# A window-attention block on one core: cubes and norm sums moved from GpSimd to VectorE, and three places of the order changed

## The chip, the cores and the metric

The kernel runs on one core of a Trainium2 chip, in one launch. The metric is the device time in microseconds of that launch. Engines are TensorE (PE, with its weight loads as PEld), VectorE (DVE), ScalarE (ACT), GpSimd (POOL) and SyncE (SP), which here only issues DMAs.

## The reference

The input is x of shape (32, 64, 16, 16). In order:

- x = x + depthwise 3x3 conv (scale, bias); x = x + FFN(x), a 1x1 conv 64 to 128, ReLU, a 1x1 conv 128 to 64.
- x = x + windowed attention, in 7x7 windows (the 16x16 image is padded to 21x21, so 9 windows), 4 heads of 16.
- the depthwise conv and the FFN again, with other weights.

The part of the attention that matters here:

```
def _focus(t):
    n0 = jnp.linalg.norm(t, axis=-1, keepdims=True)
    tp = t ** FF                                       # FF = 3
    return tp / jnp.linalg.norm(tp, axis=-1, keepdims=True) * n0
...
q = (jax.nn.relu(q) + 1e-06) / sc
k = (jax.nn.relu(k) + 1e-06) / sc
q, k = (_focus(q), _focus(k))
z = 1.0 / (jnp.einsum('bic,bc->bi', q, k.sum(axis=1)) + 1e-06)
kv2 = jnp.einsum('bjc,bjd->bcd', k, v)
y = jnp.einsum('bic,bcd,bi->bid', q, kv2, z)
```

So for each token and for q and k there are the sum of squares over 64 channels (norm2), the cubes, the sum of their squares (norm6), and the factor sqrt(norm2 / norm6). A 5x5 conv of v inside each window is added to y before the output projection.

## The kernel before

The 32 images go in 8 groups g of four; all data is float32. A group has ten blocks ("slots") of 128 tokens, eight of them for the bands of 7 rows and two for the bottom rows. Each engine has one program, written out by hand, and the engines meet through semaphores that count groups. So the order of the work is each engine's own program order.

The first half (conv, FFN) of a unit m = 0 to 7 and the last half (m = 8 to 15, the same groups after attention) use the same functions: `conv(m)`, `ffn1(m)`, `ffn2(m)` on TensorE; `widened(m)` (L357, conv result to SBUF) and `hidden(m)` (L365, ReLU, two halves) on ScalarE; `residual(m)` (L770) on VectorE.

The main loop runs over rounds n = 2 to 8, written as g1 = n-1, g2 = n-2, c = n-5, with the conv two units ahead (n+2). On each engine a round is:

- TensorE (L711 to L728): `project_qk(g1)` (in rounds from 3 on; q and k scores of group g1 to PSUM banks 3 to 5), `turn_fm(c)`, `key_sum(g2)`, `conv(n+2)`, `project_v(g1)`, `project(c)`, `key_value(g2)`, `ffn1(n+2)`, `turn_q(g2)`, `ffn2(n+2)`, in rounds 4 and 8 also five pieces of the window conv, `attend(g2)`. `project` shares its bank, and `turn_fm` its own, with the FFN's hidden layer, so `ffn1` in rounds 5 to 8 waits for `attended` on VectorE (x3_ready, L511).
- VectorE (L950 to L969): `k_raw`, `q_t`, `k_t` (g1: scores plus position, ReLU, to SBUF; L791, L782, L797), `add_fm(c)`, `q_dot(g2)` (L831), `q_scale(g2)` (a reduce at L839 and four operations over 128x40 numbers, L845 to L848, each waiting for the one before through a semaphore), `q_final(g2)` (L857, L860; turn_q on TensorE waits for it), `attended(c)` (L877), `norm2(g1)` (L809), `norm6(g1)` (L813 to L815), `k_focus(g1)` (L828), `residual(n+2)`.
- ScalarE (L453 to L465): `squares(g1)` (L386), `widened(n+2)`, `take_v(g1)`, `sixth(g1)` (squares of the cubes, L392), `take_kv(g2)` (L409, four instructions), `hidden(n+2)`, `take_qt(g2)` (L400; attend waits for it), `ratio(g1)` (square root, L396; k_focus waits for it), the window-conv copies, `take_y(g2)`.
- GpSimd (L348 to L353): `cubes(g)` (L312: squares times t, 128x1280), `halves2(g)` (L320) and `halves6(g)` (L326), which add the upper 32 channels to the lower 32 of the squares and of the sixth powers, so that norm2 and norm6 reduce 32 numbers and not 64; then `mask_bot(g)` (six instructions, L344) and `mask_band(g)` (three, L334), the masked copies of v that `key_value(g)` reads. The masks of a group wait for its v and for the key_value of the group before.

Ahead of the loop there is a hand-written prologue: VectorE makes the scale `inv` from `scale`, then the scaled weights, the position term `pose` and ten small steps on `kpad` and `kpn` (L920 to L929; the focus of padding tokens, which are all alike), whose square root ScalarE takes at L440. `pad_sums` (L544) turns that into the padding's share of the key sum. SyncE loads `first` (small constants), the first images, and `weights` in two pieces.

Behind the loop come the last attention steps and the second half for the groups left; each x3 goes to DRAM and back in another layout (L263 to L278) before its conv.

```
def q_t(g):
    eng.wait_ge(qk_ps, g + 1)
    if g >= 2:
        eng.wait_ge(t3_ready, g - 1)
```

Of the kernel before, what the change touches and what calls it, by code (L numbers as in the profile page):

```python
# [31 lines left out]
         ("f0b1", 1), ("f0b2", 1), ("f1b1", 1), ("f1b2", 1), ("dwcb", 1), ("projb", 1), ("scale", C)]  # L32
WEIGHTS = [("w1_0", 128), ("f0s1", 128), ("w2_0", C), ("f0s2", C), ("wqk", 128), ("wv", C),
           ("postok", 2 * C), ("pos", C), ("proj", 128), ("w1_1", 128), ("f1s1", 128), ("w2_1", C), ("f1s2", C)]
# [72 lines left out]
def window_block_kernel(nc, x, first, weights, consts, matrix, x3_out, out):  # L107
# [6 lines left out]
    with ExitStack() as ctx:  # L114
# [3 lines left out]
        def sem(name):  # L118
            return ctx.enter_context(nc.semaphore(name))
# [49 lines left out]
        half2 = sb("half2", 128, 2 * NS, C // 2)  # L169
# [24 lines left out]
        half2_ready, half6_ready = sem("half2_ready"), sem("half6_ready")  # L194
# [105 lines left out]
        @block.gpsimd  # L300
        def _(eng):
            eng.memset(x3[:, :, :, PX:GAP], 0.0).then_inc(zeroed, 1)
            eng.memset(wqk[:, :, :], 0.0).then_inc(zeroed, 1)
            eng.wait_ge(c_in, 16)

            def cubes(g):

                eng.wait_ge(sq_ready, g + 1)
                eng.wait_ge(tk_ready, g + 1)
                if g >= 2:  # L310
                    eng.wait_ge(q2_ready, g - 1)
                eng.tensor_tensor(t3[:, g % 2, :, :], sq[:, :, :], tqk[:, g % 2, :, :], ALU.mult).then_inc(t3_ready, 1)  # L312

            def halves2(g):

                if g >= 1:
                    eng.wait_ge(ratio_ready, g)
                eng.wait_ge(sq_ready, g + 1)
                halves = sq[:, :, :].rearrange("p s (k c) -> p (s k) c", c=C)
                eng.tensor_tensor(half2[:, :, :], halves[:, :, 0:C // 2], halves[:, :, C // 2:C], ALU.add).then_inc(half2_ready, 1)  # L320

            def halves6(g):

                eng.wait_ge(s6_ready, g + 1)
                halves = s6[:, :, :].rearrange("p s (k c) -> p (s k) c", c=C)
                eng.tensor_tensor(halves[:, :, 0:C // 2], halves[:, :, 0:C // 2], halves[:, :, C // 2:C], ALU.add).then_inc(half6_ready, 1)  # L326

            def mask_band(g):

                eng.wait_ge(v_ready, 2 * (g + 1))  # L330
                if g >= 1:
                    eng.wait_ge(kv_ps, g)
                for w in range(3):
                    last = eng.tensor_scalar(vmb[:, w, :, :], vband[:, g, :, :], cc("win_band")[:, w:w + 1], 0.0,  # L334
                                             ALU.mult, ALU.add)
                last.then_inc(vm_ready, 1)

            def mask_bot(g):

                eng.wait_ge(v_ready, 2 * (g + 1))  # L340
                if g >= 1:
                    eng.wait_ge(kv_ps, g)
                for w in range(6):
                    last = eng.tensor_scalar(vmt[:, w, :, :], vbot[:, g, :, :], cc("win_bot")[:, w:w + 1], 0.0,  # L344
                                             ALU.mult, ALU.add)
                last.then_inc(vm_ready, 1)

            for g in range(NG):  # L348
                cubes(g)
                halves2(g)  # L350
                halves6(g)
                mask_bot(g)
                mask_band(g)  # L353

        @block.scalar
        def _(eng):
# [79 lines left out]
            hidden(0)  # L436
            widened(1)
            hidden(1)
            eng.wait_ge(pad_ratio, 1)
            eng.activation(kpn[:, 2:3], kpn[:, 3:4], ACT.Sqrt).then_inc(pad_root, 1)  # L440
            squares(0)
            widened(2)
            hidden(2)
            take_v(0)
            sixth(0)
            widened(3)
            ratio(0)
# [28 lines left out]
        def _(eng):  # L476
# [225 lines left out]
            conv(2)  # L702
            ffn1(2)
            project_v(0)
            ffn2(2)
            pad_sums()
            project_qk(1)
# [3 lines left out]
            for n in range(2, LAST):  # L711
# [41 lines left out]
        def _(eng):  # L753
# [52 lines left out]

            def norm2(g):
                eng.wait_ge(half2_ready, g + 1)
                step.mark(eng.tensor_reduce(nrm[:, 0, :], half2[:, :, :], AX_X, ALU.add))  # L809

            def norm6(g):
                eng.wait_ge(half6_ready, g + 1)
                link(eng.tensor_reduce(nrm[:, 1, :], s6[:, :, :].rearrange("p s (k c) -> p (s k) c", c=C)[:, :, 0:C // 2], AX_X, ALU.add))  # L813
                link(eng.reciprocal(nrm[:, 2, :], nrm[:, 1, :]))
                eng.tensor_tensor(nrm[:, 3, :], nrm[:, 0, :], nrm[:, 2, :], ALU.mult).then_inc(ratio_ready, 1)  # L815
# [20 lines left out]

            def q_scale(g):
                eng.wait_ge(prod_ready, g + 1)
                link(eng.tensor_reduce(den[:, 0, :], q2[:, :, :].rearrange("p s (h c) -> p (s h) c", c=HD), AX_X, ALU.add))  # L839
# [67 lines left out]
            link(eng.tensor_scalar(etile[:, :], inv[:, :], EPS, None, ALU.mult))  # L907
            eng.wait_ge(warmed, 1)
# [11 lines left out]
            link(eng.tensor_tensor(kpad[:, 0, :], ww("pos", 49), inv[0:49, :], ALU.mult))  # L920
            link(eng.tensor_scalar(kpad[:, 1, :], ww("pos", 49), 0.0, EPS, ALU.max, ALU.add))
            link(eng.tensor_tensor(kpad[:, 2, :], kpad[:, 1, :], inv[0:49, :], ALU.mult))
            link(eng.tensor_tensor(kpad[:, 3, :], kpad[:, 2, :], kpad[:, 2, :], ALU.mult))
            link(eng.tensor_reduce(kpn[:, 0:1], kpad[:, 3, :], AX_X, ALU.add))
            link(eng.tensor_tensor(kpad[:, 4, :], kpad[:, 2, :], kpad[:, 3, :], ALU.mult))
            link(eng.tensor_tensor(kpad[:, 3, :], kpad[:, 4, :], kpad[:, 4, :], ALU.mult))
            link(eng.tensor_reduce(kpn[:, 1:2], kpad[:, 3, :], AX_X, ALU.add))
            link(eng.reciprocal(kpn[:, 1:2], kpn[:, 1:2]))
            eng.tensor_tensor(kpn[:, 3:4], kpn[:, 0:1], kpn[:, 1:2], ALU.mult).then_inc(pad_ratio, 1)  # L929
# [4 lines left out]
            eng.wait_ge(pad_root, 1)  # L934
            eng.tensor_scalar(kpad[:, 5, :], kpad[:, 4, :], kpn[:, 2:3], None, ALU.mult).then_inc(pads_focused, 1)
            residual(2)
            norm2(0)
            norm6(0)
# [3 lines left out]
            eng.tensor_copy(kf[0:32, 8:10, :], bank(7)[0:32, 448:512].unsqueeze(1).broadcast_to([32, 2, C])).then_inc(pads_taken, 1)  # L942
            eng.wait_ge(pads_taken, 1)
            k_focus(0)
            k_raw(1)
            q_t(1)
            k_t(1)
            residual(3)

            for n in range(2, LAST):  # L950
# [20 lines left out]
            q_dot(7)  # L971
            q_scale(7)
# [63 lines left out]
```

## Time and profile before

| | |
|---|---|
| runs | 221.69, 225.83, 232.74 us (median 225.83) |
| profiled execution | 221.69 us, span of its records 220.1 us |
| mean granted TensorE clock | 0.961 |
| busy | PE 188.8, PEld 100.9, DVE 137.8, ACT 96.1, POOL 85.4 us |
| chain that ended last | PE 52%, DVE 32%, issue 7%, DMA 4%, ACT 3% of the span |

The span is from the first to the last instruction of one profiled execution. The chain is followed back from the last instruction, at each step to what released it. The granted clock is a share of TensorE's full speed, 2.4 GHz; the other level is 1.2 GHz. In rows of the timeline, neighbouring instructions of a line are merged (x4), and what stands in brackets is the idle time of the engine before them and what ended it. A merged TensorE row can hold waiting between its instructions.

### The profile page before, as it was taken

What the parts mean: (1) busy time and instruction counts of PE and PEld (TensorE: products, weight loads), DVE (VectorE), ACT (ScalarE), POOL (GpSimd) and SP (SyncE); (2) the same over time, 40 slices, a digit from 0 to 9 for tenths busy, and PEclk for the clock granted to TensorE, in tenths of its full rate; (3) what the DMA queues carried; (4) which work ended last, traced back from release to release, by engine and by line L of the source; (5) the groups of instructions that cost most, each with busy time, mean ns of one, the idle gap of its engine ahead of it and who ended that gap; (6) DMA issues with size and microseconds to landing.
All of it is one profiled execution on the core that took longest, in us unless ns stands there. A gap on an engine that the chain in (4) does not pass through costs nothing.

```text
span 220.1 us, 4725 instructions
## 1 busy us (share of the span) xinstructions
PE 188.8 (86%) x1938; PEld 100.9 (46%) x1938; DVE 137.8 (63%) x227; ACT 96.1 (44%) x152; POOL 85.4 (39%) x102
## 2 busy tenths in 40 slices
PE   7899697979959959995899499869959999899783
PEld 6323442537526427852475264527525936532120
DVE  3529058997995998099649947973997075122111
ACT  3335533491482385337316533661374416323521
POOL 1000764784594297039506920980395000000000
PEclk9999699999988999999699979988999999999999
DMA  6999907640000000000420170027004505667822
GB/s 146 236 252 201 170 0 190 166 93 3 0 4 0 3 1 0 3 3 0 140 62 3 48 176 27 0 62 187 1 0 135 118 0 151 171 151 184 208 84 95
DMA packets 15092, 19.12 MB, mean 87 GB/s; under 512 B 2288, under 2 KB 10608, under 8 KB 15072
## 3 DMA queue, kind: packets, MB, share of 16 engines
q1 hardware_dynamic: 13744, 17.63, 33.6%
q10 hardware_dynamic: 1328, 1.20, 2.3%
q8 instruction: 15, 0.25, 0.5%
q14 instruction: 5, 0.04, 0.1%
HBM read 14.50 MB, written 4.33 MB: 86 GB/s over the span
## 4 chain that ended last, share of the span: by engine, by line
PE 52%; DVE 32%; issue 7%; DMA 4%; ACT 3%; SPq 0%; POOL 0%; DVEq 0%; ACTq 0%; POOLq 0%
PE ps L498 8%; PE ps L522 8%; PE ps L630 8%; DVE den L845 6%; PE ps L516 5%; DVE den L846 4%; PE ps L536 3%; PE ps L647 3%; DVE tqk L803 3%; DVE den L848 3%; PE ps L690 3%; DMA xr<-x_out 2%; DVE den L839 2%; DVE q L834 2%; DVE x L877 2%
## 5 line engine op out<-in xcount | busy, mean ns | idle before, releaser
L312 POOL TENSOR_TENSOR t<-sq,tqk 128x1280 f32<-128x1280 f32 x8 | 23.2, 2897 | 79.1 <-ACT sq L386 79.1
L498 PE MATMUL ps<-xr,dwst 96*32 96x480 f32 (+1 forms) x384 | 42.8, 579 | 1.6 <-DMA xr<-x_out 1.4
L516 PE MATMUL ps<-x,w1t 64*128 64x512 f32 x64 | 19.3, 678 | 16.4 <-DVE x L877 12.6
L371 ACT ACTIVATE hid<-ps,fst 128x512 f32<-128x512 f32 x32 | 20.2, 688 | 21.5 <-PE ps L516 21.5
L522 PE MATMUL ps<-hid,w2t 128*64 128x512 f32 x64 | 23.8, 726 | 1.7 <-ACT hid L371 1.5
L363 ACT ACTIVATE x<-ps,fst 128x512 f32<-128x512 f32 x16 | 11.0, 686 | 27.5 <-PE ps L498 27.5
L498 PEld LDWEIGHTS ps<-xr,dwst 96*32 96x32 f32 x384 | 11.0, 109 | 26.2 <-issue 21.7
L409 ACT ACTIVATE kv<-ps,cst 128x288 f32<-128x288 f32 x32 | 19.0, 759 | 5.7 <-PE ps L586 5.7
L630 PEld LDWEIGHTS ps<-qt,kv 64*64 64x64 f32 x576 | 17.8, 137 | 7.8 <-issue 7.7
L386 ACT ACTIVATE sq<-tqk 128x1280 f32<-128x1280 f32 x8 | 10.2, 1271 | 24.8 <-DVE tqk L803 24.8
L775 DVE SCALAR_TENSOR_TENSOR y<-ps,fst,x 128x512 f32<-128x512 f32 x8 | 6.0, 751 | 22.3 <-PE ps L522 22.0
L344 POOL TENSOR_SCALAR vmt<-vbot,cst 128x128 f32<-128x128 f32 x48 | 19.8, 430 | 0.0
L630 PE MATMUL ps<-qt,kv 64*64 64x14 f32 (+2 forms) x576 | 18.5, 212 | 0.0
L795 DVE TENSOR_TENSOR kraw<-ps,pose 128x640 f32<-128x640 f32 x8 | 6.6, 823 | 18.5 <-PE ps L540 18.5
L334 POOL TENSOR_SCALAR vmb<-vband,cst 128x512 f32<-128x512 f32 x24 | 18.0, 762 | 0.0
L516 PEld LDWEIGHTS ps<-x,w1t 64*128 64x128 f32 x64 | 5.1, 189 | 27.5 <-issue 19.5
L828 DVE TENSOR_TENSOR kf<-t,foc 112x512 f32<-112x512 f32 (+2 forms) x24 | 12.7, 530 | 7.0 <-ACT foc L396 6.7
L845 DVE TENSOR_TENSOR den<-den,foc 128x40 f32<-128x40 f32 x8 | 15.6, 1955 | 0.3
L415 ACT ACTIVATE y<-ps 128x512 f32<-128x512 f32 x8 | 4.8, 597 | 20.9 <-PE ps L630 20.9
L326 POOL TENSOR_TENSOR s<-s 128x640 f32<-128x640 f32 x8 | 12.4, 1551 | 3.0 <-ACT s L392 3.0
L320 POOL TENSOR_TENSOR half<-sq 128x640 f32<-128x640 f32 x8 | 12.4, 1546 | 0.0
L582 PE MATMUL ps<-vmb,kf 128*64 128x192 f32 x128 | 12.2, 332 | 0.0
(107 smaller groups left out, 293.4 us busy)
## 6 DMA issues: line engine op xcount, KB each, us to landing
xr<-x_out SPq DMA_DIRECT2D x16, 264.0 KB, 4.6
xr<-in_x SPq DMA_DIRECT2D x16, 240.0 KB, 6.6
x_out<-x SPq DMA_DIRECT2D x8, 272.0 KB, 2.2
xr<-x_out SPq DMA_DIRECT2D x8, 272.0 KB, 3.3
xr<-in_x SPq DMA_DIRECT2D x8, 256.0 KB, 4.9
out<-y SPq DMA_DIRECT2D x8, 256.0 KB, 3.3
tband<-in_matrix ACTq DMA_DIRECT2D x1, 784.0 KB, 6.4
wts<-in_weights SPq DMA_DIRECT2D x1, 448.0 KB, 7.6
```

Of the source, the lines that this page charges most:

```text
L312: eng.tensor_tensor(t3[:, g % 2, :, :], sq[:, :, :], tqk[:, g % 2, :, :], ALU.mult).then_inc(t3_ready, 1)
L320: eng.tensor_tensor(half2[:, :, :], halves[:, :, 0:C // 2], halves[:, :, C // 2:C], ALU.add).then_inc(half2_ready, 1)
L334: last = eng.tensor_scalar(vmb[:, w, :, :], vband[:, g, :, :], cc("win_band")[:, w:w + 1], 0.0, ALU.mult, ALU.add)
L344: last = eng.tensor_scalar(vmt[:, w, :, :], vbot[:, g, :, :], cc("win_bot")[:, w:w + 1], 0.0, ALU.mult, ALU.add)
L371: eng.activation(hid[:, m % 2, a, :], bank(P_H + a), ACT.Relu, bias=ff(f"f{s}b1")).then_inc(h_ready, 1)
L409: last = eng.activation(kv[:, :, :].rearrange("p (k s) c -> p k (s c)", k=3)[:, :, h:384:NH], src[:, :, h:384:NH], ACT.Copy, scale=cc("hea ...
L498: last = eng.matmul(dst[:, :, max(-dx, 0):HW - max(dx, 0)], dwst[:, s, tile % 2, dx + 1, :], taps_of(m, tile, dx), start=(dx == 0), stop=( ...
L516: eng.matmul(bank(P_H + a), w1t[p, s, :], x1[p, m % 2, :], start=True, stop=True).then_inc(h_ps, 1)
L522: last = eng.matmul(dw_bank(m)[64 * a:64 * a + 64], w2t[:, s, :], hid[:, m % 2, a, :], start=True, stop=True)
L630: last = eng.matmul(dst, kv[p, slot, :], src, start=True, stop=True)
L828: last = eng.tensor_tensor(kf[p, slots, :], t3[p, g % 2, slots, C:TC], f[p, slots], ALU.mult)
L845: link(eng.tensor_tensor(by_head(1), by_head(0), fq, ALU.mult))
```

## The change

Four things change.

1. GpSimd keeps only the masks. Cubes are computed on VectorE, in the loop behind a new `q_sum` (the reduce that was the first step of `q_scale`). halves2 and halves6 are gone; norm2 and norm6 reduce all 64 channels.
2. In the loop, `attended(c)` on VectorE moves ahead of `q_scale`, and `project(c)` on TensorE ahead of `project_v(g1)`.
3. The prologue: `pos` moves from `weights` to `first`, the ten `kpad` steps move ahead of the wait for the second piece of the weights, and the square root between `hidden(0)` and `widened(1)`.
4. The first group: `project_v(0)` ahead of `ffn1(2)`, `project_qk(1)` ahead of `ffn2(2)`, group 1's `k_raw`, `q_t`, `k_t` ahead of `residual(2)`; on ScalarE `take_v(0)` ahead of `hidden(2)` and `ratio(0)` ahead of `widened(3)`.

```diff
-         ("f0b1", 1), ("f0b2", 1), ("f1b1", 1), ("f1b2", 1), ("dwcb", 1), ("projb", 1), ("scale", C)]
+         ("f0b1", 1), ("f0b2", 1), ("f1b1", 1), ("f1b2", 1), ("dwcb", 1), ("projb", 1), ("scale", C), ("pos", C)]
...
-           ("postok", 2 * C), ("pos", C), ("proj", 128), ("w1_1", 128), ("f1s1", 128), ("w2_1", C), ("f1s2", C)]
+           ("postok", 2 * C), ("proj", 128), ("w1_1", 128), ("f1s1", 128), ("w2_1", C), ("f1s2", C)]
...
             for g in range(NG):
-                cubes(g)
-                halves2(g)
-                halves6(g)
                 mask_bot(g)
                 mask_band(g)
...
             widened(0)
             hidden(0)
+            eng.wait_ge(pad_ratio, 1)
+            eng.activation(kpn[:, 2:3], kpn[:, 3:4], ACT.Sqrt).then_inc(pad_root, 1)
             widened(1)
             hidden(1)
-            eng.wait_ge(pad_ratio, 1)
-            eng.activation(kpn[:, 2:3], kpn[:, 3:4], ACT.Sqrt).then_inc(pad_root, 1)
             squares(0)
             widened(2)
+            take_v(0)
             hidden(2)
-            take_v(0)
             sixth(0)
+            ratio(0)
             widened(3)
-            ratio(0)
             hidden(3)
...
                 eng.wait_ge(res_ready, g + 1)
+                if g == 1:
+                    eng.wait_ge(kraw_ready, 1)
+                    eng.wait_ge(tq_ready, 1)
                 if g >= 2:
                     eng.wait_ge(kv_ready, g - 1)
...
             ffn2(1)
             conv(2)
+            project_v(0)
             ffn1(2)
-            project_v(0)
+            project_qk(1)
             ffn2(2)
             pad_sums()
-            project_qk(1)
             conv(3)
...
                 conv(n + AHEAD)
-                project_v(g1)
                 if 0 <= c:
                     project(c)
+                project_v(g1)
                 key_value(g2)
...
+            def cubes(g):
+
+                eng.wait_ge(sq_ready, g + 1)
+                eng.wait_ge(tk_ready, g + 1)
+                eng.tensor_tensor(t3[:, g % 2, :, :], sq[:, :, :], tqk[:, g % 2, :, :], ALU.mult).then_inc(t3_ready, 1)
+
             def norm2(g):
-                eng.wait_ge(half2_ready, g + 1)
-                step.mark(eng.tensor_reduce(nrm[:, 0, :], half2[:, :, :], AX_X, ALU.add))
+                eng.wait_ge(sq_ready, g + 1)
+                step.mark(eng.tensor_reduce(nrm[:, 0, :], sq[:, :, :].rearrange("p s (k c) -> p (s k) c", c=C), AX_X, ALU.add))
 
             def norm6(g):
-                eng.wait_ge(half6_ready, g + 1)
-                link(eng.tensor_reduce(nrm[:, 1, :], s6[:, :, :].rearrange("p s (k c) -> p (s k) c", c=C)[:, :, 0:C // 2], AX_X, ALU.add))
+                eng.wait_ge(s6_ready, g + 1)
+                link(eng.tensor_reduce(nrm[:, 1, :], s6[:, :, :].rearrange("p s (k c) -> p (s k) c", c=C), AX_X, ALU.add))
...
+            def q_sum(g):
+                eng.wait_ge(prod_ready, g + 1)
+                step.mark(eng.tensor_reduce(den[:, 0, :], q2[:, :, :].rearrange("p s (h c) -> p (s h) c", c=HD), AX_X, ALU.add))
+                step.sum = step.n
+
             def q_scale(g):
-                eng.wait_ge(prod_ready, g + 1)
-                link(eng.tensor_reduce(den[:, 0, :], q2[:, :, :].rearrange("p s (h c) -> p (s h) c", c=HD), AX_X, ALU.add))
+                eng.wait_ge(dve_step, step.sum)
...
+            eng.wait_ge(pad_root, 1)
+            eng.tensor_scalar(kpad[:, 5, :], kpad[:, 4, :], kpn[:, 2:3], None, ALU.mult).then_inc(pads_focused, 1)
             k_raw(0)
             q_t(0)
             k_t(0)
             residual(1)
-            eng.wait_ge(pad_root, 1)
-            eng.tensor_scalar(kpad[:, 5, :], kpad[:, 4, :], kpn[:, 2:3], None, ALU.mult).then_inc(pads_focused, 1)
+            cubes(0)
+            k_raw(1)
+            q_t(1)
+            k_t(1)
             residual(2)
             norm2(0)
-            norm6(0)
...
+            norm6(0)
             eng.wait_ge(pads_taken, 1)
             k_focus(0)
-            k_raw(1)
-            q_t(1)
-            k_t(1)
             residual(3)
...
                 q_dot(g2)
+                q_sum(g2)
+                cubes(g1)
+                if 0 <= c:
+                    attended(c)
                 q_scale(g2)
                 q_final(g2)
-                if 0 <= c:
-                    attended(c)
                 norm2(g1)
                 norm6(g1)
                 k_focus(g1)
                 residual(n + AHEAD)
```

The ten `kpad` steps, left out here, stand as they were, directly behind `etile` and ahead of the wait for the second piece of the weights. `halves2`, `halves6` and their buffer and semaphores are deleted.

## Rows read from the trace of the kernel before

**Rows 1.** Stretches: us, busy (x instructions) of PE PEld DVE ACT POOL, clock, DMA
```profile
113.40:133.50 20.10, 17.19 (x187) 9.81 (x185) 15.24 (x22) 8.85 (x14) 10.42 (x12) 0.92 0.26 69
...
125.00:128.00 3.00, 2.79 (x11) 1.74 (x13) 1.97 (x5) 1.66 (x3) 2.68 (x5) 0.71 0.24 93
```

**Rows 2.** Chain of waits in order of time, round 6: start us, us, what
```profile
118.04 2.17 DVE den L845
...
120.24 1.47 DVE den L846
...
122.17 1.04 DVE den L848
...
124.40 0.67 DVE x L877
...
129.62 2.23 PE ps L630 x72
```

**Rows 3.** Timeline of TensorE and ScalarE, round 6: start us, us, instruction
```profile
119.07 1.12 PE L684 MATMUL ps<-y,wts 128*128 128x512 f32 x2
...
120.18 1.27 ACT L392 ACTIVATE s<-t 128x1280 f32<-128x1280 f32 x1 [0.21 <-POOL t L312]
...
122.34 2.37 ACT L409 ACTIVATE kv<-ps,cst 128x288 f32<-128x288 f32 x4 [0.89 <-PE ps L586]
...
125.20 1.13 PE L516 MATMUL ps<-x,w1t 64*128 64x512 f32 x4 [2.91 <-DVE x L877]
...
126.34 1.27 ACT L371 ACTIVATE hid<-ps,fst 128x512 f32<-128x512 f32 x2 [1.62 <-PE ps L516]
...
127.41 2.21 PE L522 MATMUL ps<-hid,w2t 128*64 128x512 f32 x4
...
127.52 0.60 ACT L400 ACTIVATE qt<-ps 128x512 f32<-128x512 f32 x1
```

**Rows 4.** Timeline of VectorE in the tail, with GpSimd done
```profile
179.96 0.20 DVE L845 TENSOR_TENSOR den<-den,foc 128x40 f32<-128x40 f32 x1
...
180.85 0.20 DVE L848 TENSOR_TENSOR den<-den,foc 128x40 f32<-128x40 f32 x1
...
181.62 0.75 DVE L857 TENSOR_TENSOR q<-t,den 128x256 f32<-128x256 f32 x2
```

**Rows 5.** Timeline of GpSimd, and of L857 on VectorE, round 6
```profile
117.26 2.89 POOL L312 TENSOR_TENSOR t<-sq,tqk 128x1280 f32<-128x1280 f32 x1 [9.63 <-ACT sq L386]
...
120.11 1.55 POOL L320 TENSOR_TENSOR half<-sq 128x640 f32<-128x640 f32 x1
...
121.61 1.53 POOL L326 TENSOR_TENSOR s<-s 128x640 f32<-128x640 f32 x1
...
123.12 2.55 POOL L344 TENSOR_SCALAR vmt<-vbot,cst 128x128 f32<-128x128 f32 x6
123.24 0.86 DVE L857 TENSOR_TENSOR q<-t,den 128x256 f32<-128x256 f32 x2
...
125.66 2.02 POOL L334 TENSOR_SCALAR vmb<-vband,cst 128x512 f32<-128x512 f32 x3
```

**Rows 6.** Groups by line and shape, VectorE: busy us, mean ns of one
```profile
L813 DVE TENSOR_REDUCE nrm<-s 128x20 f32<-128x640 f32 x8 | 6.4, 805 | 1.1 <-POOL s L326 1.1
...
L918 DVE TENSOR_TENSOR pose<-wts,inv 128x512 f32<-128x512 f32 x1 | 0.7, 681 | 0.0
...
L918 DVE TENSOR_TENSOR pose<-wts,inv 128x128 f32<-128x128 f32 x1 | 0.3, 292 | 0.0
```

**Rows 7.** Timeline of rounds 3 and 4: take_kv, and turn_q's first transpose
```profile
61.74 2.37 ACT L409 ACTIVATE kv<-ps,cst 128x288 f32<-128x288 f32 x4
...
64.83 0.47 PE L611 MATMUL ps<-cst,q 128*128 128x128 f32 x1 [2.33 <-DVE q L860]
...
82.95 0.33 PE L611 MATMUL ps<-cst,q 128*128 128x128 f32 x1 [2.63 <-DVE q L860]
```

**Rows 8.** Timeline of the prologue: ratio(0) and residual(3)
```profile
34.08 0.21 ACT L396 ACTIVATE foc<-nrm 128x20 f32<-128x20 f32 x1
...
38.44 0.75 DVE L775 SCALAR_TENSOR_TENSOR x<-ps,fst,x 128x512 f32<-128x512 f32 x1
```

More of the change, by code:

```diff
@@ L168, in window_block_kernel @@
         s6 = sb("s6", 128, NS, TC)
-        half2 = sb("half2", 128, 2 * NS, C // 2)
         nrm = sb("nrm", 128, 4, 20)
@@ L193, in window_block_kernel @@
         qk_ps, v_ps, tq_ready, kraw_ready, tk_ready = sem("qk_ps"), sem("v_ps"), sem("tq_ready"), sem("kraw_ready"), sem("tk_ready")
-        half2_ready, half6_ready = sem("half2_ready"), sem("half6_ready")
         sq_ready, t3_ready, s6_ready = sem("sq_ready"), sem("t3_ready"), sem("s6_ready")
@@ L304, in _ @@
             eng.wait_ge(c_in, 16)
[L306 to L326, printed above, removed]
             def mask_band(g):
@@ L907, in _ @@
             link(eng.tensor_scalar(etile[:, :], inv[:, :], EPS, None, ALU.mult))
+            link(eng.tensor_tensor(kpad[:, 0, :], ff("pos", 49), inv[0:49, :], ALU.mult))
+            link(eng.tensor_scalar(kpad[:, 1, :], ff("pos", 49), 0.0, EPS, ALU.max, ALU.add))
+            link(eng.tensor_tensor(kpad[:, 2, :], kpad[:, 1, :], inv[0:49, :], ALU.mult))
+            link(eng.tensor_tensor(kpad[:, 3, :], kpad[:, 2, :], kpad[:, 2, :], ALU.mult))
+            link(eng.tensor_reduce(kpn[:, 0:1], kpad[:, 3, :], AX_X, ALU.add))
+            link(eng.tensor_tensor(kpad[:, 4, :], kpad[:, 2, :], kpad[:, 3, :], ALU.mult))
+            link(eng.tensor_tensor(kpad[:, 3, :], kpad[:, 4, :], kpad[:, 4, :], ALU.mult))
+            link(eng.tensor_reduce(kpn[:, 1:2], kpad[:, 3, :], AX_X, ALU.add))
+            link(eng.reciprocal(kpn[:, 1:2], kpn[:, 1:2]))
+            eng.tensor_tensor(kpn[:, 3:4], kpn[:, 0:1], kpn[:, 1:2], ALU.mult).then_inc(pad_ratio, 1)
             eng.wait_ge(warmed, 1)
@@ L919, in _ @@
                                        inv[:, :].unsqueeze(1).broadcast_to([128, n, C]), ALU.mult))
[L920 to L929, printed above, removed]
+            eng.wait_ge(pad_root, 1)
+            eng.tensor_scalar(kpad[:, 5, :], kpad[:, 4, :], kpn[:, 2:3], None, ALU.mult).then_inc(pads_focused, 1)
             k_raw(0)
@@ L971, in _ @@
             q_dot(7)
+            q_sum(7)
             q_scale(7)
```

## The prediction

> **What bounds the kernel now.** I read the busy time by stretch first, then the chain of waits through one round of the main loop, then the timeline of each engine in that round. I take round n = 6 (113.4 to 133.5 us) as the pattern: rounds 5 to 8 share its code (round 8 adds the second half of the window convolution).
>
> The stretches show no engine full: in the 20.10 us round TensorE has work for 17.19 (waits inside a block counted in), VectorE for 15.24, ScalarE for 8.85, GpSimd for 10.42, at a mean granted clock of 0.92 [rows 1]. So the chain decides. It runs on VectorE from the new scores to q_sum's reduce, then through three tiny operations, L845 (2.17 us), L846 (1.47) and L848 (1.04), each over 128x40 numbers, then q_final and `attended` (L877, ends 125.07), and only then to TensorE: ffn1 from 125.20, later attend from 129.62 [rows 2]. TensorE had stood 2.91 us in front of that ffn1 [rows 3].
>
> The tiny operations are not slow themselves. In the tail, where GpSimd is done, L845 and L848 take 0.20 each, L857 0.75 for two [rows 4]. In the round they end when a GpSimd multiply or add ends: L312 ends 120.15 and L845 120.21; L320 ends 121.66 and L846 121.71; L326 ends 123.14 and L848 123.21 [rows 2, 5]. VectorE waits for whole GpSimd instructions: 2.17 + 1.47 + 1.04, less about 0.20 each, is 4.1 us of waiting per round.
>
> **The change part by part.**
>
> *GpSimd gives up cubes and halves.* L312, L320 and L326 leave it (2.89 + 1.55 + 1.53), and with them the 4.1 us. What stays are nine masks per round (2.55 + 2.02) [rows 5].
>
> *VectorE gets them.* An elementwise step costs 681 ns for 512 columns and 292 for 128, so 1.013 ns a column: cubes over 1280 columns is 0.68 + 768 x 1.013 = 1.46 us. A reduce over 640 takes 805 ns; over 1280, 805 + 640 x 1.013 = 1.45 us, so 0.65 more, twice [rows 6]. Added: 1.46 + 1.30 = 2.8, removed 4.1: VectorE has 1.3 us less per round. The bounds of cubes: 1.3 (columns alone) and 2.89 (GpSimd's time for it); I take the VectorE rows, the same engine.
>
> *The round walked again, from 118.02, when q_sum ends.* Nothing before has changed, and the squares have been ready since about 117.2. Cubes: to 119.48. `project` on TensorE now stands directly behind the conv and takes 1.12 [rows 3]; with the conv done near 117.8 it ends at 118.95, so `attended` need not wait: 119.48 + 0.67 = 120.15, against 125.07. q_scale as in the tail, 0.20 + 0.20 + 0.41 + 0.20 with issue, 1.1: 121.25. q_final 1.0 (the pair 0.75 [rows 4] and the third, 0.3): 122.3, against 124.4.
>
> TensorE: `project`, project_v and key_value only change places, so key_value still ends when it did, just before take_kv's start at 122.34 [rows 3]. ffn1 finds x3 ready and starts at once: 122.3 + 1.13 = 123.4. turn_q finds q2 ready (122.3): to about 124.3.
>
> What is late next is ScalarE's string, in program order. project_v ends 1.12 later than before, so take_v (0.9) runs 120.3 to 121.1 and sixth (1.27) to 122.4; that meets key_value's end. Then take_kv 2.37, to 124.75; hidden 1.27, to 126.0; take_qt 0.60, to 126.6 [rows 3]. ffn2's second half needs hidden's end; at the full clock it takes half of 1.1, to 126.6. attend starts at 126.65 against 129.62: 2.95 us less.
>
> Behind it on VectorE: norm2 to 123.75, norm6 with its two small steps to 125.7, k_focus behind ratio (on ScalarE behind take_qt, 126.85) to 128.15, residual to 128.9. The next round's first VectorE step is due at 133.5 - 2.95 = 130.6, so VectorE has 1.7 us to spare: the longer reduces are hidden by its wait for attend and the next projection. If that cover went, they would cost their 1.30 a round. Masks start behind key_value, at 122.3, and last 4.6 us, with some 10 us until the next key_value: hidden.
>
> *Clock.* Behind the 2.91 us gap the granted clock is 0.71 in 125 to 128 [rows 1] and ffn2's four matmuls take 2.21 us [rows 3], where the full clock gives 1.1. With gaps near 1 us in front of ffn2 I count on the full clock. Round 8 kept its clock behind the same gap, so it has about 0.85 less to gain: 2.1.
>
> *Rounds 3 and 4* have no `attended`; there TensorE waits for q_final in front of turn_q, 2.33 and 2.63 us [rows 7]. q_final comes 4.1 - 1.46 = 2.6 earlier less a few tenths for the masks beside it. Round 3: take_kv 61.55 (61.74 before), hidden, take_qt, attend at 65.5, about the whole wait: 2.3. Round 4: hidden holds ffn2 sooner, and I take half of the wait, 1.3.
>
> *Prologue and round 2.* The ten small pad steps go into VectorE's wait for the second weight load; k_raw(0) comes about 1.2 earlier. `pos` moves with them into the first load, which grows by half; its readers have over 3 us before the first conv, so nothing (0.2 at most, if the image loads behind it slip). Sqrt's table load moves between hidden(0) and widened(1): 0.1. project_qk(1) goes up, and its two new waits name reads that are done by then. Against this, ratio(0) now stands in front of widened(3) on ScalarE, and so behind norm6(0). With cubes(0) and group 1's three scores steps ahead of it I get ratio(0) at 33.6 against 34.08 [rows 8], and widened(3) right behind it, some 0.3 later than before; TensorE's ffn1(3) and ffn2(3) wait for it. But residual(3), at 38.44 behind group 1's scores before [rows 8], finds them done and runs at about 37.2, and conv(4) with it. I take 1.1 for both, between a loss of 1 (the gap drops the clock) and a gain of 2.2 (all the moved steps).
>
> *A rule against the change.* Beside the masks the q_final pair took 0.86, alone 0.75 [rows 2, 4, 5]: 0.1, and I count that. The Trainium skill (SBUF — State Buffer, Who interferes with whom) says that a VectorE instruction with two SBUF inputs and a GpSimd instruction that reads SBUF exclude each other for the whole of an instruction, whichever began first. By that rule cubes and q_final could each stand behind a mask, 0.42 to 0.67 us by the rows, up to 1 us a round where they meet; the waits for L312, L320 and L326 agree with it, the q_final pair beside the masks hardly.
>
> **The sum.** 1.1 + 2.3 + 1.3 + 3 x 2.95 + 2.1 = 15.7 us. The tail, behind round 8, has no GpSimd work and keeps its order: it only shifts. The profiled execution took 221.69 (its span is 220.1, with 1.6 around it): 221.69 - 15.7 = **206.0 us**. It is the lowest of the three runs shown, whose median is 225.83; a median of later runs may lie some 4 above the sum, which the range takes in.
>
> **The rivals.**
>
> *The string on ScalarE takes most of it.* If sixth and take_kv come 1.1 later (the whole of `project` moved ahead of project_v), or the clock still falls in front of ffn2, attend gains 1.9, not 2.95, and the early rounds 1 each: 15.7 - 4 x 1.05 - 2 = 9.5, so 212. For it: its margin against key_value is nil in my walk. Against: both start points agree within 0.1.
>
> *More than that.* If the clock stays full everywhere and round 4 gains its whole 2.63, with the prologue at 2.2: 206.0 - 1.3 - 1.1 - 2.5 = 201.
>
> *It doesn't do what it says.* If L845, L846 and L848 stay slow without GpSimd's multiplies, q_final ends at 126.5; attend follows near 128.4, 1.2 early in rounds 5 to 8, and 1.45 (cubes) late in 2 to 4: 221.69 - 4.8 + 4.35 - 1.1 = 220. The tail rows speak against it [rows 4].
>
> *Slower: the masks shut VectorE out.* The place is q_final, which in rounds 2 to 4 now falls where the masks begin. If its two-input steps wait not for one mask but until all nine are through (4.6 us), q_final in round 3 ends at 66.9 and not at 64.8, and attend is 0.8 late; round 4 is 1.6 late, round 2 about 1; rounds 5 to 8 are level (q_final at 127.9, attend 0.15 late): 221.69 + 4 - 1.1 = 224.6. It decides from where q_final starts after key_value's end. For it: L845 waited for all of L312. Against: the pair of 0.86 beside masks.
>
> **How the numbers follow.** Forecast 0.62; ScalarE's string 0.20; more 0.06; no effect 0.06; slower 0.06. The range, 200 to 216, holds the first three with the runs' spread and leaves out the last two and some of the second. About 2% is what a measurement of this kernel can tell from no change. Faster by more: 0.62 + 0.20 + 0.06 = 0.88. The no-effect case and half of the slower one lie within 2%: 0.09. The other half, 0.03, is slower.
>
> **What would show it.** Right: L845's and L848's successors at 0.2 us in every round; cubes near 1.46 and both reduces near 1.45 on VectorE; no wait of ffn1 for x3; rounds 5 to 7 near 17.1 us apart; take_kv starting at key_value's end, and hidden as what ffn2 waits for; the tail as long as now. Wrong: take_kv waiting for sixth by more than 0.5, k_raw waiting for VectorE rather than for the projection (the cover of the reduces gone), clock below 0.9 in rounds 5 to 7, cubes far above 1.5 beside a mask, or a prologue in which conv(4) starts later than now because ratio(0) holds widened(3).

## The result

| | before | changed |
|---|---|---|
| median of 12 runs, us | 225.96 (221.13 to 232.74) | 209.38 (206.66 to 211.82) |
| profiled execution, us | 221.69 | 208.22 |
| its span, us | 220.1 | 206.4 |
| its mean granted clock | 0.961 | 0.983 |

The ratio is 0.939, with a 95% interval of 0.932 to 0.946: 6.1% faster. It takes only the runs within 1.5% of each kernel's fastest; the medians of all runs would give 0.927. The forecast was 206.0 in a range of 200 to 216, 7.1% below the profiled execution of before. The profiled pair gives 13.5 us where 15.7 were expected; the spans, 13.7.

In stretches, rounds 5 to 7 have gained nearly what was expected, and the first group nothing. The second row is round 6 [rows 1]; columns as there.

```profile
28.50:40.00 11.50, 9.93 (x40) 3.12 (x44) 6.24 (x12) 3.37 (x5) 0.00 (x0) 0.70 0.55 137
...
107.60:124.90 17.30, 16.07 (x188) 9.20 (x186) 13.71 (x23) 8.49 (x14) 4.13 (x9) 1.00 0.29 78
```

Round 6 has 16.07 us of TensorE in 17.3 at the full clock, where it had 17.19 in 20.10 at 0.92. GpSimd has 4.13 left of 10.42, VectorE 13.71 of 15.24. In 28.5 to 40 us, the end of the prologue, the granted clock is 0.70; before, it was 1.00 there.

The timeline of round 6 in the changed kernel. L787 is cubes, L863 `attended`, L831 to L834 the tiny operations, L843 the q_final pair, L791 norm2, L382 take_kv, L489 ffn1, L344 hidden, L495 ffn2, L606 attend:

```profile
112.70 1.48 DVE L787 TENSOR_TENSOR t<-sq,tqk 128x1280 f32<-128x1280 f32 x1
...
114.10 0.75 DVE L863 SCALAR_TENSOR_TENSOR x<-ps,projc,x 128x512 f32<-128x512 f32 x1
...
114.76 0.19 DVE L831 TENSOR_TENSOR den<-den,foc 128x40 f32<-128x40 f32 x1
...
115.64 0.20 DVE L834 TENSOR_TENSOR den<-den,foc 128x40 f32<-128x40 f32 x1
115.69 1.27 ACT L365 ACTIVATE s<-t 128x1280 f32<-128x1280 f32 x1
115.88 0.76 DVE L843 TENSOR_TENSOR q<-t,den 128x256 f32<-128x256 f32 x2
...
116.76 1.48 DVE L791 TENSOR_REDUCE nrm<-sq 128x20 f32<-128x1280 f32 x1
117.00 1.13 PE L489 MATMUL ps<-x,w1t 64*128 64x512 f32 x4
117.12 2.39 ACT L382 ACTIVATE kv<-ps,cst 128x288 f32<-128x288 f32 x4 [0.15 <-PE ps L562]
...
119.29 1.24 ACT L344 ACTIVATE hid<-ps,fst 128x512 f32<-128x512 f32 x2
...
120.01 1.65 PE L495 MATMUL ps<-hid,w2t 128*64 128x512 f32 x4 [1.23 <-ACT hid L344]
...
121.59 2.27 PE L606 MATMUL ps<-qt,kv 64*64 64x49 f32 x72
```

L831 takes 0.19 where L845 took 2.17 [rows 2], and ffn1 starts without a wait where it stood for 2.91 [rows 3]. take_kv waits 0.15 for key_value, and ffn2 1.23 for hidden: ScalarE is what is late. The chain of waits in the same round reads the same way; VectorE is no longer on it:

```profile
116.43 0.67 PE ps L562 x4
...
117.69 1.82 ACT kv L382 x3
119.51 0.45 ACT hid L344
...
120.01 1.65 PE ps L495 x4
121.66 2.20 PE ps L606 x72
```

Behind its last step of the round VectorE waits 2.25 us for the next projection.

The missing part is in the prologue. L779 is group 1's k_t, L751 residual(2) and residual(3), L471 conv(3), L369 ratio(0), L336 widened(3), L495 ffn2(3):

```profile
26.62 1.08 DVE L779 SCALAR_TENSOR_TENSOR tqk<-kraw,etile 128x640 f32<-128x640 f32 x1
27.62 0.74 DVE L751 SCALAR_TENSOR_TENSOR x<-ps,fst,x 128x512 f32<-128x512 f32 x1
...
28.51 4.37 PE L471 MATMUL ps<-xr,dwst 96*32 96x512 f32 x24 [1.78 <-DVE x L751]
...
32.79 0.22 ACT L369 ACTIVATE foc<-nrm 128x20 f32<-128x20 f32 x1 [6.70 <-DVE nrm L797]
...
32.94 0.69 ACT L336 ACTIVATE x<-ps,fst 128x512 f32<-128x512 f32 x1
...
35.57 2.54 PE L495 MATMUL ps<-hid,w2t 128*64 128x512 f32 x4 [0.77 <-ACT hid L344]
...
38.16 0.75 DVE L751 SCALAR_TENSOR_TENSOR x<-ps,fst,x 128x512 f32<-128x512 f32 x1 [3.34 <-PE ps L495]
```

conv(3) waits 1.78 us for residual(2), which stands behind group 1's three scores steps; behind that gap the clock is low, and conv(3) takes 4.4 us, where a conv at the full clock takes 2.68. residual(3), at 38.44 before [rows 8], is at 38.16. So conv(3) begins 2.2 us earlier than before (28.51, 30.75) and conv(4) 0.5 later (39.81, 39.33).

### The profile page after: what moved, and what is told of

Read it like the earlier page. It is cut to its first block, busy times and chain, and to the rows that moved or that the text cites. A ratio compares the mean times of both kernels' runs of the same rounds, so it can differ in the third digit from the quotient of the medians.

```text
span 206.4 us, 4705 instructions
## 1 busy us (share of the span) xinstructions
PE 185.3 (90%) x1938; PEld 98.6 (48%) x1938; DVE 127.8 (62%) x235; ACT 94.3 (46%) x152; POOL 34.5 (17%) x78
## 4 chain that ended last, share of the span: by engine, by line
PE 76%; ACT 9%; DVE 4%; DMA 4%; issue 4%; SPq 0%; POOL 0%; DVEq 0%; POOLq 0%
PE ps L471 17%; PE ps L495 10%; PE ps L606 9%; ACT kv L382 6%; PE ps L558 6%; PE ps L512 4%; PE ps L538 4%; PE ps L660 4%; PE ps L489 4%; PE ps L623 4%; PE ps L577 3%; PE ps L562 3%; PE ps L666 2%; DMA xr<-x_out 2%; PE ps L516 2%
## 5 line engine op out<-in xcount | busy, mean ns | idle before, releaser
L471 PE MATMUL ps<-xr,dwst 96*32 96x480 f32 (+1 forms) x384 | 44.5, 598 | 2.8 <-DVE x L751 1.8
L320 POOL TENSOR_SCALAR vmt<-vbot,cst 128x128 f32<-128x128 f32 x48 | 17.2, 379 | 120.9 <-PE ps L562 98.4
L495 PE MATMUL ps<-hid,w2t 128*64 128x512 f32 x64 | 23.3, 644 | 10.2 <-ACT hid L344 10.2
L344 ACT ACTIVATE hid<-ps,fst 128x512 f32<-128x512 f32 x32 | 20.1, 687 | 12.9 <-PE ps L489 12.9
L471 PEld LDWEIGHTS ps<-xr,dwst 96*32 96x32 f32 x384 | 11.6, 112 | 27.9 <-issue 24.9
L336 ACT ACTIVATE x<-ps,fst 128x512 f32<-128x512 f32 x16 | 11.0, 685 | 23.2 <-PE ps L471 23.2
L382 ACT ACTIVATE kv<-ps,cst 128x288 f32<-128x288 f32 x32 | 19.1, 765 | 3.0 <-PE ps L562 2.8
L489 PE MATMUL ps<-x,w1t 64*128 64x512 f32 x64 | 18.1, 640 | 2.6 <-ACT x L336 1.7
L606 PEld LDWEIGHTS ps<-qt,kv 64*64 64x64 f32 x576 | 17.4, 135 | 4.9 <-issue 4.8
L751 DVE SCALAR_TENSOR_TENSOR y<-ps,fst,x 128x512 f32<-128x512 f32 x8 | 6.0, 751 | 21.3 <-PE ps L495 21.2
L606 PE MATMUL ps<-qt,kv 64*64 64x14 f32 (+2 forms) x576 | 18.1, 210 | 0.0
L310 POOL TENSOR_SCALAR vmb<-vband,cst 128x512 f32<-128x512 f32 x24 | 16.9, 719 | 0.0
L495 PEld LDWEIGHTS ps<-hid,w2t 128*64 128x64 f32 x64 | 5.3, 138 | 20.8 <-ACT hid L344 16.7
L810 DVE TENSOR_TENSOR kf<-t,foc 112x512 f32<-112x512 f32 (+2 forms) x24 | 10.6, 443 | 6.8 <-ACT foc L369 6.6
L787 DVE TENSOR_TENSOR t<-sq,tqk 128x1280 f32<-128x1280 f32 x8 | 11.9, 1483 | 0.7 <-ACT sq L359 0.7
L791 DVE TENSOR_REDUCE nrm<-sq 128x20 f32<-128x1280 f32 x8 | 11.8, 1478 | 0.0
L795 DVE TENSOR_REDUCE nrm<-s 128x20 f32<-128x1280 f32 x8 | 11.8, 1475 | 0.0
L489 PEld LDWEIGHTS ps<-x,w1t 64*128 64x128 f32 x64 | 4.9, 184 | 13.0 <-issue 7.6
```

The lines of the kernel that those rows point to most:

```text
L344: eng.activation(hid[:, m % 2, a, :], bank(P_H + a), ACT.Relu, bias=ff(f"f{s}b1")).then_inc(h_ready, 1)
L382: last = eng.activation(kv[:, :, :].rearrange("p (k s) c -> p k (s c)", k=3)[:, :, h:384:NH], src[:, :, h:384:NH], ACT.Copy, scale=cc("hea ...
L471: last = eng.matmul(dst[:, :, max(-dx, 0):HW - max(dx, 0)], dwst[:, s, tile % 2, dx + 1, :], taps_of(m, tile, dx), start=(dx == 0), stop=( ...
L489: eng.matmul(bank(P_H + a), w1t[p, s, :], x1[p, m % 2, :], start=True, stop=True).then_inc(h_ps, 1)
L495: last = eng.matmul(dw_bank(m)[64 * a:64 * a + 64], w2t[:, s, :], hid[:, m % 2, a, :], start=True, stop=True)
L606: last = eng.matmul(dst, kv[p, slot, :], src, start=True, stop=True)
```

## The experiments

Theory A: in rounds 5 to 8 the price was one wait, ffn1's for `attended`; whatever ends it, ScalarE's string is next. Rival B: GpSimd's hold on VectorE is what had to go. Theory C: the changed first group costs what the prologue should have gained; rivals D and E: it doesn't.

**Order alone, and order undone.** In the kernel before, only this was changed (the split of q_sum from q_scale as in the change):

```diff
-                project_v(g1)
                 if 0 <= c:
                     project(c)
+                project_v(g1)
...
                 q_dot(g2)
+                q_sum(g2)
+                if 0 <= c:
+                    attended(c)
                 q_scale(g2)
                 q_final(g2)
-                if 0 <= c:
-                    attended(c)
```

> The kernel before with only the loop order of the change: project ahead of project_v, attended behind q_sum and ahead of q_scale; GpSimd keeps cubes and halves. Theory A (in rounds 5 to 8 the price was TensorE's wait for attended, and any edit that ends it leaves ScalarE's string v, sixth, take_kv, hidden, take_qt as the bound): L845 to L848 stay slow (about 2, 1.5, 1.0 us), yet rounds 5 to 7 shrink from 20.1 to about 17.2 us, rounds 2 to 4 and the prologue stay, span near 220.1 - 10.5 = 209.6. Rival B (the gain comes from the 4.1 us of VectorE waiting for GpSimd, which stay here): rounds 5 to 7 stay above 19 us, span above 216.

Rounds 5 to 7 took 17.25, 17.26 and 17.26 us, as short as in the changed kernel, with cubes and halves still on GpSimd. In the timeline of round 6 (L881 is `attended`, L850 the second tiny operation, L861 the q_final pair):

```profile
121.36 2.89 POOL L312 TENSOR_TENSOR t<-sq,tqk 128x1280 f32<-128x1280 f32 x1 [5.74 <-ACT sq L386]
...
123.03 0.75 DVE L881 SCALAR_TENSOR_TENSOR x<-ps,projc,x 128x512 f32<-128x512 f32 x1 [0.92 <-PE ps L684]
...
124.35 1.45 DVE L850 TENSOR_SCALAR den<-den 128x40 f32<-128x40 f32 x1
...
126.51 2.02 DVE L861 TENSOR_TENSOR q<-t,den 128x256 f32<-128x256 f32 x2
```

VectorE still waits, but `attended` now sits inside a wait that was there anyway, and q_final, late as it is, is done at 128.8, in time for turn_q to end at 129.6, just before ScalarE starts take_qt (129.70). Theory A holds for these rounds. The whole kernel took 218.28 in the median, 209.71 to 221.83: rounds 3 and 4 keep their wait for q_final (2.33 and 1.81 us), and in the profiled execution (span 216.5, clock 0.942) the low clock behind it nearly doubles attend and the projection of round 3 (2.27 and 1.16 elsewhere):

```profile
67.79 0.33 PE L611 MATMUL ps<-cst,q 128*128 128x128 f32 x1 [2.33 <-DVE q L864]
...
70.19 4.01 PE L630 MATMUL ps<-qt,kv 64*64 64x49 f32 x72
74.12 2.08 PE L536 MATMUL ps<-wqk_bd,x 64*128 64x128 f32 x16
```

Rounds 3 and 4 are together 4.0 us longer than before in this execution, and what lies ahead of round 3 is 3.0 longer, with TensorE at the half clock from 28 to 32 us. The expected span of 209.6 was met only by the one execution at a clock of 0.992 (208.2). So the order alone can give most of the gain; how often it would is not shown.

Then the reverse, the changed kernel with these two places put back:

```diff
-                if 0 <= c:
-                    project(c)
                 project_v(g1)
+                if 0 <= c:
+                    project(c)
...
-                if 0 <= c:
-                    attended(c)
                 q_scale(g2)
                 q_final(g2)
+                if 0 <= c:
+                    attended(c)
```

> The changed kernel with the loop order of before: project behind project_v, attended behind q_final; cubes and norms stay on VectorE. Theory A: attended ends about 122.3 on the scale of round 6, when key_value ends, so ffn1 waits 0.1 to 0.3 us; rounds 5 to 7 stay at 17.2 to 17.6, span 206.4 to 208. Rival B': the order brought the gain, rounds 5 to 7 go back to 19 us or more, span above 212.

Rounds 5 to 7: 17.26 each, span 207.4, ratio to before 0.938 (0.923 to 0.953). In round 6 `attended`, last again, ends at 116.90, and ffn1 starts at 117.07 without a wait. The order is worth nothing once the engine move is there. In these rounds either edit alone ends the wait; both together gain no more.

**What holds VectorE.** The changed kernel with one multiply more per group on GpSimd, of constants into a buffer that nobody reads (in this and the next two cuts of code the buffer and the semaphore that guards it are left out):

```diff
             for g in range(NG):
+                eng.wait_ge(t3_ready, g + 1)
+                eng.tensor_tensor(scr[:, 0:1024], wts[:, 0:1024], wts[:, 64:1088], ALU.mult)
                 mask_bot(g)
```

> The changed kernel with one more GpSimd multiply per group, 1024 columns, of constants into a scratch buffer that nobody reads, started when cubes are done. Theory (VectorE's operations with two SBUF inputs stand still while a GpSimd multiply with two SBUF inputs runs): the multiply takes 2.3 us, the first of the 128x40 operations of q_scale goes from 0.19 to about 2 us in the rounds, attended (one input from PSUM) stays at 0.75; the span grows by less than 2 us, as ScalarE's string hides it in rounds 5 to 8. Rival: the tiny operations were slow for their data (a result just written), not for GpSimd: they stay at 0.2.

Round 6, timeline (L871 is `attended`, L839 the first tiny operation):

```profile
119.80 0.74 DVE L871 SCALAR_TENSOR_TENSOR x<-ps,projc,x 128x512 f32<-128x512 f32 x1
119.96 2.37 POOL L332 TENSOR_TENSOR scr<-wts 128x1024 f32<-128x1024 f32 x1 [9.71 <-DVE t L795]
...
120.46 1.94 DVE L839 TENSOR_TENSOR den<-den,foc 128x40 f32<-128x40 f32 x1
```

The multiply ends at 122.33 and L839 at 122.40; `attended`, with one input from PSUM, is not held: in the kernel with the order alone, above, it began 1.7 us into a GpSimd multiply and took its 0.75 all the same. No data connect the two, so the hold is GpSimd's. The Trainium skill (SBUF — State Buffer, Who interferes with whom) has the rule: a VectorE instruction with two SBUF inputs and a GpSimd instruction that reads SBUF contend for one shared pair of ports, which is locked for a whole instruction. This pair agrees, 1.94 us against 0.19 alone. Rounds 5 to 7 stay at 17.25, as expected, since ScalarE hides the 1.8 us there. The span of 212.8 is 6.4 above the changed kernel's, where less than 2 was expected: rounds 3 and 4 are 3.3 and 1.6 us longer (19.39 and 22.24 against 16.05 and 20.62). In round 3 turn_q waits for q_final again, 2.12 us, and attend behind it takes 4.01 for 2.27.

**What bounds the rounds now.** One more copy per round on ScalarE, between take_kv and hidden, and in another kernel one more reduce on VectorE, behind q_final:

```diff
                 take_kv(g2)
+                eng.activation(scr[:, g2 % 2, :], wts[:, 0:512], ACT.Copy)
                 hidden(n + AHEAD)
```

> The changed kernel with one extra ScalarE copy of 512 constants per round, into a scratch buffer nobody reads, between take_kv and hidden (about 0.6 to 0.7 us). Theory A (behind key_value's end ScalarE's string take_kv, hidden, take_qt sets attend): rounds 5 to 7 grow from 17.26 by the copy's whole time, to 17.8 to 17.95, and the rounds 2 to 4 as well; the span by 4 to 5 us. Rival F (TensorE or VectorE bounds the rounds now): rounds stay below 17.4.

```diff
                 q_final(g2)
+                eng.tensor_reduce(scr[:, g2, :], wts[:, 0:512].rearrange("p (s c) -> p s c", c=C), AX_X, ALU.add)
                 norm2(g1)
```

> The changed kernel with one extra VectorE reduce of 512 constants per round into a scratch buffer nobody reads, between q_final and norm2 (0.65 to 0.7 us). Theory A: VectorE has 1.7 us to spare behind residual, so rounds 5 to 7 stay at 17.2 to 17.35 and the span within 0.5 us of the changed kernel's. Rival G (VectorE bounds the rounds, the longer reduces cost their 1.3 us): rounds grow by 0.6 or more.

With the copy on ScalarE rounds 5 to 7 take 17.83, 17.82 and 17.81: 0.56 more. hidden begins 0.53 behind the copy's start, so the string is longer by that:

```profile
127.34 0.64 ACT L438 ACTIVATE scr<-wts 128x512 f32<-128x512 f32 x1
...
127.87 1.25 ACT L346 ACTIVATE hid<-ps,fst 128x512 f32<-128x512 f32 x2
...
128.60 1.65 PE L501 MATMUL ps<-hid,w2t 128*64 128x512 f32 x4 [1.78 <-ACT hid L346]
```

With the reduce on VectorE they take 17.27, 17.25 and 17.27: nothing. So in these rounds ScalarE's string binds and VectorE doesn't. The copy's span, 217.7, is 10.1 above that of the changed kernel on the same chip (207.6), and not 4 to 5: 3.4 of it lie ahead of round 3, where conv(3) took 5.13 us, 2.0 in round 4 and 1.9 behind the rounds (conv(15) waited 1.94 us for its image, 0.16 in the other), more than the copy's own time explains. The reduce's span, 208.9, is 1.3 above the 207.6, more than the expected 0.5; but attend(7) starts at 178.7 in both, so the 1.3 lie behind the rounds, where nothing was added: conv(15) waited 1.50 us for its image there, 0.16 in the changed kernel.

**The first group.** Two swaps, alone and together, then norm2(0) moved as well:

```diff
-            k_raw(1)
-            q_t(1)
-            k_t(1)
             residual(2)
+            k_raw(1)
+            q_t(1)
+            k_t(1)
...
             sixth(0)
-            ratio(0)
             widened(3)
+            ratio(0)
             hidden(3)
```

> The changed kernel with only residual(2) ahead of group 1's scores; ratio(0) stays ahead of widened(3). Theory C: conv(3) near 26.8, full clock, done at 29.5; but widened(3) stands behind ratio(0), near 33.5, so TensorE idles 4 us and the clock falls behind it; conv(4) between 38 and 39.8, little gained (0 to 1.5). Rival: conv(3) alone was the price, conv(4) near 36.5.

> The changed kernel with only ratio(0) behind widened(3). conv(3) still ends near 32.9, when ratio(0) was done at 33.0 in any case: no change, conv(4) at 39.5 to 39.9. Rival: ratio(0) was what held ffn1(3), conv(4) at 38.5 or earlier.

> The changed kernel with two swaps in the prologue: residual(2) ahead of group 1's k_raw, q_t, k_t on VectorE, and ratio(0) behind widened(3) on ScalarE. Theory C (the prologue's missing gain is conv(3) behind residual(2): 1.78 us of TensorE idle, then the low clock): conv(3) starts near 26.8 at the full clock and takes 2.7 us, not 4.4; key_sum(0) waits for k_focus(0), near 35; conv(4) near 36.3, not 39.8; span 202.5 to 203.5. Rival D (conv(4) is set by VectorE's chain to k_focus and residual(3), whatever conv(3) does): conv(4) after 38.5, span above 205.

> As the two swaps, and norm2(0) directly behind cubes(0), in VectorE's wait for ffn2(2). Theory C: norm2's 1.48 us come off the chain to k_focus(0); conv(4) near 34.9, span 1.0 to 1.5 below the kernel with the two swaps, near 201.5. Rival D: no more than 0.3 us below it.

conv(3) started at 27.0 to 27.3 wherever residual(2) was ahead, and ran at the full clock. But conv(4) came at 42.1 with the first swap alone (one execution, span 209.3), 38.8 with the second alone (one execution, 205.3), 38.8 with both (208.7) and 37.2 with norm2(0) too (205.3, ratio 0.920, 0.902 to 0.937; one of its four runs, left out of the ratio, took 439.82 us, for a cause not known). With the first swap alone TensorE stood 4.65 us for widened(3), behind ratio(0) at 33.5, as expected; the slow matmuls that followed put conv(4) later than the 38 to 39.8 expected. The expectation for both, 36.3, failed on a step I had not walked, and the numbers are rival D's (after 38.5, above 205). This is the timeline of the kernel with both swaps (L797 ends norm6(0), L344 is hidden(3)):

```profile
30.74 1.13 PE L489 MATMUL ps<-x,w1t 64*128 64x512 f32 x4 [0.80 <-ACT x L336]
...
33.53 0.18 DVE L797 TENSOR_TENSOR nrm<-nrm 128x20 f32<-128x20 f32 x1
33.74 0.22 ACT L369 ACTIVATE foc<-nrm 128x20 f32<-128x20 f32 x1 [3.06 <-DVE nrm L797]
...
33.87 0.67 ACT L344 ACTIVATE hid<-ps,fst 128x512 f32<-128x512 f32 x1
...
34.59 1.88 PE L495 MATMUL ps<-hid,w2t 128*64 128x512 f32 x4 [2.72 <-ACT hid L344]
```

ffn1(3) is done at 31.9, but hidden(3) stands behind ratio(0) just as widened(3) did: the gap has moved by one instruction, and VectorE's chain to norm6(0) holds conv(4) through ratio(0). With norm2(0) ahead TensorE still stood 1.33 us for hidden(3), and ffn2(3) took 2.55 us: 37.2, not 34.9. With the second swap alone conv(3), behind the same 1.78 us, took 2.7 us and not 4.4, for the clock alone; its expectation (no change) is judged beside the second profile of the changed kernel, at the end of this section.

Next I undid the whole reordering of the first group, keeping cubes(0) on VectorE and the pad steps early. In short: TensorE ffn1(2), project_v(0), ffn2(2), pad_sums, project_qk(1); group 1's scores behind k_focus(0); take_v(0) behind hidden(2), ratio(0) behind widened(3).

> The changed kernel with the first group's order of before on all three engines (project_v(0), project_qk(1) on TensorE; group 1's scores behind k_focus(0) on VectorE; take_v(0) and ratio(0) on ScalarE); cubes(0) stays on VectorE, the pad steps stay early. Theory C: conv(3) starts near 28 without a wait in front of it, at the full clock; conv(4) near 36, not 39.8: the reordered first group costs 3 us or more, span 202.5 to 204. Rival E: the reordering of the first group was a gain and undoing it loses: conv(4) at 40 or later, span above 206.4.

conv(3) at 28.5 with no wait in front, conv(4) at 36.71, span 203.3; 205.52 in the median (205.03 to 206.09), ratio 0.916 (0.904 to 0.927). Theory C holds; rival E falls.

Last, an order in which norm6(0) is early enough that ratio(0) is in nobody's way, and the changed kernel again on the same chip:

```diff
             cubes(0)
+            norm2(0)
             k_raw(1)
-            q_t(1)
-            k_t(1)
             residual(2)
-            norm2(0)
+            norm6(0)
...
-            norm6(0)
             eng.wait_ge(pads_taken, 1)
             k_focus(0)
+            q_t(1)
+            k_t(1)
             residual(3)
```

> The changed kernel with the first group put in the order in which its data come: on VectorE cubes(0), norm2(0), k_raw(1), residual(2), norm6(0), the pad copies, k_focus(0), q_t(1), k_t(1), residual(3); TensorE and ScalarE as in the changed kernel (ratio(0) stays ahead of widened(3), as norm6(0) is now done by 29). Theory C (the changed order costs by residual(2) standing behind group 1's scores and by ratio(0), late, standing ahead of widened(3) or hidden(3)): conv(3) near 27 at the full clock; ratio(0) near 29; hidden(3) without a wait for ratio(0); conv(4) at 34 to 35, against 39.8 in the changed kernel and 36.7 with the old order; span 200.5 to 202. Rival D (VectorE's chain sets conv(4) anyway): conv(4) after 36.5, span above 203.

> The changed kernel as it is, beside the three others on the same chip: span 205 to 208, rounds 5 to 7 at 17.26, conv(3) behind a wait of 1.8 us. What is asked is where its own spread comes from: if from the clock, conv(3) and ffn2(3) differ from run to run and the rounds don't.

```profile
27.48 2.68 PE L471 MATMUL ps<-xr,dwst 96*32 96x512 f32 x24 [0.26 <-DVE x L751]
...
29.28 0.22 ACT L369 ACTIVATE foc<-nrm 128x20 f32<-128x20 f32 x1 [2.71 <-DVE nrm L797]
...
30.21 0.69 ACT L336 ACTIVATE x<-ps,fst 128x512 f32<-128x512 f32 x1 [0.71 <-PE ps L471]
...
35.71 2.68 PE L471 MATMUL ps<-xr,dwst 96*32 96x512 f32 x24
```

ratio(0) is done before conv(3) ends; conv(4) is at 35.71, 0.7 later than hoped, of which 0.5 may be the start (the first conv began at 7.28, at 6.79 in the changed kernel); span 202.6 (200.5 to 202 expected) at a clock of 1.000. Four runs took 203.83 to 206.77, median 204.95, ratio 0.912 (0.902 to 0.921). Beside it the changed kernel took 208.18 to 211.49, median 208.95, ratio 0.926 (0.915 to 0.937), with conv(3) behind 1.78 us again. The new order is the best version found, 4 us below the change; the old order of the first group, on another chip, is level with it within its spread.

In this second profile of the changed kernel rounds 5 to 7 are as in the first (17.26, 17.27, 17.25), and the first group is not. conv(3) took 2.67 us behind the same wait and was done at 31.6; then TensorE stood for widened(3), which ScalarE started only behind ratio(0) (33.18):

```profile
34.03 1.43 PE L489 MATMUL ps<-x,w1t 64*128 64x512 f32 x4 [2.46 <-ACT x L336]
36.22 2.55 PE L495 MATMUL ps<-hid,w2t 128*64 128x512 f32 x4 [0.76 <-ACT hid L344]
...
41.13 2.86 PE L471 MATMUL ps<-xr,dwst 96*32 96x512 f32 x24
```

conv(4) is at 41.13. The kernel with ratio(0) behind widened(3), with as fast a conv(3), had it at 38.76. So where conv(3) keeps the full clock, ratio(0) does hold ffn1(3), for some 2.4 us, and the second swap's expectation of no change failed.

## Why the prediction was right, and where it missed

Gains by stretch, from when project_qk's last matmuls (L540 before, L516 after) and attend start in either profile:

| | expected | measured |
|---|---|---|
| prologue and round 2 | 1.1 | -0.5 (53.20 to 53.68) |
| round 3 | 2.3 | 2.07 (18.12 to 16.05) |
| round 4 | 1.3 | 0.83 (21.45 to 20.62) |
| rounds 5, 6, 7 | 2.95 each | 2.80, 2.79, 2.95 |
| round 8, to attend | 2.1 | 1.88 (20.72 to 18.84) |
| behind it | 0 | 0.86 |

- The walk of the round came out in these places: cubes 1.48 (1.46 expected) and reduces 1.48 (1.45), tiny operations at 0.2, `attended` and q_final before key_value's end, take_kv at key_value's end, ffn2 behind hidden, 17.26 to 17.29 us a round (17.1). That VectorE's longer reduces are hidden was shown by the added reduce.
- Its reading of the gain was too narrow. I credited the round's 2.95 us to VectorE's 4.1 us of waiting. That wait is GpSimd's, as the added multiply shows, but in rounds 5 to 8 ending it is one of two sufficient edits; the order alone gives the same 17.26. Only in rounds 3 and 4, where the wait was for q_final itself, is the engine move needed.
- The step that failed is the prologue's 1.1, which came out at -0.5. I had residual(3) at 37.2 and conv(4) with it; they came at 38.16 and 39.81. Two things stood in the way, one on the list and one not. residual(2) behind group 1's scores was nowhere in the walk: 1.78 us of idle TensorE in both profiles of the changed kernel, with 1.7 us more for conv(3) and 0.9 for ffn2(3) (2.54 against 1.65) at the low clock behind it in the first. ratio(0) in front of widened(3) was the danger I named, at 33.6. In the first profile it came at 32.8, just as the slow conv(3) ended, and cost next to nothing; in the second, behind a fast conv(3), TensorE stood 2.46 us in front of ffn1(3) where 0.8 is usual, and the low clock came behind that. In both, conv(4) was later than before, which, if ratio(0) was the cause, I had given as a sign of being wrong. Undoing the order gave conv(4) at 36.7. My bounds were a loss of 1 and a gain of 2.2; the 1.1 lies above their middle, without a reason given.
- Round 4 was sized by halving a wait, without a walk: 0.83, not 1.3. The tail's 0.86 was not expected, and that it made good half of the prologue's miss is luck: conv(15) waited 0.54 us for its image, 1.38 before. In the profiles of this document that wait is anything from 0.16 us (the second one of the changed kernel) to 1.94; why it varies is open.
- The rivals: ScalarE's string took over, but not 1.1 later. The masks did not shut VectorE out, but they were hardly beside it: cubes (1.48 to 1.49 in every group) and, in round 6, q_final were done before the first mask began at 117.25. In round 3 the end of q_final overlapped the masks; the pair took 0.76 there too, and the six masks 2.43 for 2.11 to 2.15 in the other rounds. A small step that did meet a mask grew: the last of norm6 in round 4 took 0.47 for 0.18.

## What to carry to other kernels

When a wait disappears under two edits made together, try each alone: here, in rounds 5 to 8, either was enough, and the bound behind them was a third engine's program order, found by adding 0.6 us to it. Moving an instruction up on one in-order engine moves down whatever another engine waits for behind it; walk that one first, above all where TensorE then idles. Count a gap in front of TensorE with the slower matmuls that can follow it: here 1.8 us of waiting was followed by 2.6 us of slower matmuls in one profile of a kernel, and by a conv at the full clock in another.

## What was not expected of the hardware

The spread of the kernel before, 221 to 233 us, goes with the clock more than with the work: spans of 220.1 at a mean granted clock of 0.961 and of 229.7 at 0.917, while the best version here, with no wait of 2 us left in front of TensorE in the rounds, stays within 3 us in its four runs, at 1.000 in the profiled one. And a one-input operation was held too: in round 3 of the kernel with the added multiply, the 128x40 add of a constant took 2.35 us, to the end of the multiply beside it, as L846 had [rows 2].
